# A short power behind GpSimd's scatters, and weight sums on other steps, in a cross-attention and mixture-of-experts kernel

## What was changed

Three things change. The 16 parts of the down weights are summed on other steps of the sweep: `SUMS_AT` begins with steps 7 and 9 and no longer holds 58 and 62, GpSimd's own sum stands one step later than ScalarE's part (except for step 9), and the loads' places and semaphores follow. GpSimd gets a new instruction, `rest`, a power of 2 elements per partition on a tile that nobody else reads; it stands behind the x1 scatters of the end of the sweep and behind the scatter of each block but the last, and it waits only for the rest before it. The norms, gaps and turned gaps of the last batch move in between the scatters at the end of the sweep. Last, `number` on VectorE writes the row numbers by `scalar_tensor_tensor` with a tile of zeros, in place of `tensor_scalar`.

```diff
--- before.py
+++ after.py
@@ -74,8 +74,10 @@
 
 WARM = 44, 12
 
-SUMS_AT = sorted([*range(TB * 2 + 3, B, TB), B - 6, B - 2])
+SUMS_AT = [TB + 3, TB * 2 + 1, *range(TB * 2 + 3, B, TB)]
 assert len(SUMS_AT) == 2 * E
+ADDED_AT = [t + 1 if t % TB == TB - 1 else t for t in SUMS_AT]
+WEIGHTS_AT = [max(t - 6, TB + 1 + i) for i, t in enumerate(SUMS_AT)]
 TICKS = 2 * NQ + 3
 TALLY, EARLY_TABLE = TB * BA + 4, TB * BA + 10
 RANKED, SHARED, PACE, TABLE, SKIP = 1, 5, 3, 27, 34
@@ -128,7 +130,7 @@
         ident = const_sb[:, IDENT:IDENT + P]
         before, after, ones, tile_of = sb("before", [P], BF16), sb("after", [P], BF16), sb("ones", [P], BF16), sb("tile_of", [B], BF16)
         base = sb("base", [2 * E], BF16)
-        nhalf = sb("nhalf", [2, TB])
+        nhalf, pause = sb("nhalf", [2, TB]), sb("pause", [2, 2])
         pad, zeros = sb("pad", [ZW]), sb("zeros", [S])
         t1 = sb("t1", [2, KG])
         z_own = sb("z_own", [RO, ZW])
@@ -186,10 +188,10 @@
 
         x_loaded = [sem(f"x_loaded{i}") for i in range(RX)]
         cc_loaded = [sem(f"cc_loaded{i}") for i in range(RC)]
-        const_loaded, g_loaded, wg_loaded, dn_loaded, dn_hi_ready, dn_low_left, dn_ready = map(
-            sem, ("const_loaded", "g_loaded", "wg_loaded", "dn_loaded", "dn_hi_ready", "dn_low_left", "dn_ready"))
-        mask_loaded = sem("mask_loaded")
-        set_up, ones_set, pad_set, before_ready = sem("set_up"), sem("ones_set"), sem("pad_set"), sem("before_ready")
+        const_loaded, g_loaded, wg_loaded, dn_hi_ready, dn_low_left, dn_ready = map(
+            sem, ("const_loaded", "g_loaded", "wg_loaded", "dn_hi_ready", "dn_low_left", "dn_ready"))
+        mask_loaded, dn_loaded = sem("mask_loaded"), [sem(f"dn_loaded{i}") for i in range(4)]
+        rested, set_up, ones_set, pad_set, before_ready = sem("rested"), sem("set_up"), sem("ones_set"), sem("pad_set"), sem("before_ready")
         st1_done, mv1_ready, early_step, norm_step, xn_ready = map(sem, ("st1_done", "mv1_ready", "early_step", "norm_step", "xn_ready"))
         x_stats, x1_stats, moment, x_scale_ready, x_norm_ready = map(sem, ("x_stats", "x1_stats", "moment", "x_scale_ready", "x_norm_ready"))
         xT_done, xnT_ready, scores_done = map(sem, ("xT_done", "xnT_ready", "scores_done"))
@@ -297,9 +299,9 @@
                     if n == 10:
                         sp.wait_ge(pad_set, 2)
                     sp.dma_start(x1_rows[at:at + P, :], pad[:, D:ZW]).then_inc(padded[0], 16)
-                if n + 6 in SUMS_AT:
-                    i = SUMS_AT.index(n + 6)
-                    sp.dma_start(dn_part(i).bitcast(F32), dn[:, i % 2, i // 2, :]).then_inc(dn_loaded, 16)
+                if n in WEIGHTS_AT:
+                    i = WEIGHTS_AT.index(n)
+                    sp.dma_start(dn_part(i).bitcast(F32), dn[:, i % 2, i // 2, :]).then_inc(dn_loaded[i % 4], 16)
 
             def load_block(q):
                 k, at = divmod(q, NQ)
@@ -607,7 +609,7 @@
 
             def down_hi(i):
 
-                act.wait_ge(dn_loaded, 16 * (i + 1))
+                act.wait_ge(dn_loaded[i % 4], 16 * (i // 4 + 1))
                 if i >= 2:
                     act.wait_ge(dn_ready, i - 1)
                 act.activation(dn_hi[:, i % 2, :].bitcast(F32R), dn_part(i).bitcast(F32), ACT.Copy, scale=const_sb[:, SIGN:SIGN + 1]).then_inc(dn_hi_ready, 1)
@@ -873,7 +875,8 @@
 
             def number(m):
 
-                dve.tensor_scalar(xe[:, slots_of(m), TOKEN].bitcast(I32), const_sb[:, IDS:IDS + TB], float(TB * P * m), None, ALU.add).then_inc(token_ready, 1)
+                dve.scalar_tensor_tensor(out=xe[:, slots_of(m), TOKEN].bitcast(I32), in0=const_sb[:, IDS:IDS + TB], scalar=float(TB * P * m),
+                                         in1=zeros[:, 0:TB], op0=ALU.add, op1=ALU.add).then_inc(token_ready, 1)
 
             def centre_g():
                 dve.wait_ge(mean_done, 1)
@@ -1271,6 +1274,12 @@
                 pool.indirect_dma_start(out=x1_rows[:, :], out_offset=rows_at(row, ROW1), in_=row, in_offset=None,
                                         bounds_check=ROWS - 1, oob_is_err=False).then_inc(x1_scattered[m % (RE // TB)], 16)
 
+            def rest(i):
+
+                if i >= 1:
+                    pool.wait_ge(rested, i)
+                pool.tensor_tensor(pause[:, 1, :], pause[:, 0, :], nhalf[:, 0, 0:2], ALU.pow).then_inc(rested, 1)
+
             def down_parts(i):
 
                 pool.wait_ge(dn_low_left, i + 1)
@@ -1288,9 +1297,10 @@
 
             pool.memset(ones[:], 1.0).then_inc(ones_set, 1)
             pool.memset(nhalf[:], -0.5).then_inc(set_up, 1)
+            pool.memset(pause[:], 1.0).then_inc(set_up, 1)
             pool.memset(avg, 1.0 / D).then_inc(avg_set, 1)
             pool.memset(pad[:], 0.0).then_inc(pad_set, 1)
-            pool.wait_ge(set_up, 1)
+            pool.wait_ge(set_up, 2)
             for i in range(len(early)):
                 early_norms(i)
             pool.wait_ge(pad_set, 1)
@@ -1309,17 +1319,25 @@
                 if in_sweep(t, 7) and (t - 7) % TB == 0:
                     gaps((t - 7) // TB)
                     turn_gaps((t - 7) // TB)
-                if t in SUMS_AT:
-                    down_parts(SUMS_AT.index(t))
-            for n in range(SWEEP - 10, B - TB):
-                scatter_x1(n)
+                if t in ADDED_AT:
+                    down_parts(ADDED_AT.index(t))
+            last = range(SWEEP - 10, B - TB)
+            scatter_x1(last[0])
             norms(NB - 1)
+            scatter_x1(last[1])
             gaps(NB - 1)
             turn_gaps(NB - 1)
+            rests = iter(range(2 * NQ + 2 * TB))
+            for n in last[2:]:
+                scatter_x1(n)
+                rest(next(rests))
             for q in range(2 * NQ):
                 scatter_block(q)
+                if q + 1 < 2 * NQ:
+                    rest(next(rests))
                 if q % 3 == 2 and q // 3 in range(TB):
                     scatter_x1(B - TB + q // 3)
+                    rest(next(rests))
 
 
 def kernel(x, ctx_2048, mask_BxS2_bk0, L0_ffn_G, L0_ffn_gate_w, L0_ffn_up_w, L0_ffn_down_w, L0_ffn_lora_A, L0_ffn_lora_B):
```

## What the kernel has to compute

```python
x = x + xattn(layernorm(x), ctx_2048, mask)      # 64 sequences of 128 rows, 512 features
x = x + ffn(layernorm(x))

def ffn(x):                                      # E = 8 experts, F = 64, top 2, low rank 16
    scores = softmax(einsum('bsh,he->bse', x, G))
    value, indices = top_k(scores, 2)
    w = einsum('bsk,bske->bse', value, one_hot(indices, E))
    gated = silu(einsum('bsh,efh->bsef', x, gate_w)) * einsum('bsh,efh->bsef', x, up_w)
    out = einsum('bsef,bse,ehf->bsh', gated, w, down_w)
    lr = einsum('bsh,erh->bser', x, lora_A)
    return out + einsum('bser,bse,ehr->bsh', lr, w, lora_B)
```

## Baseline

| | |
|---|---|
| Median of 3 runs | 533.34 us (533.24 to 533.75) |
| Profiled execution, its own time | 531.13 us |
| Its span | 529.3 us, mean granted TensorE clock 0.989 |
| TensorE busy | 498.9 us (94%) |
| VectorE busy | 469.5 us (89%) |
| ScalarE busy | 344.8 us (65%) |
| GpSimd busy | 281.4 us (53%), 381 instructions |
| Chain that ended last, by engine | TensorE 79%, VectorE 6%, issue 5%, GpSimd 1% |
| HBM traffic | 114.04 MB read, 78.73 MB written |

### Profiler output for the unedited kernel

The page is one execution under the profiler, slowest core; times in us unless marked ns, Lnnn a source line. Parts: engine busy times, 40 slices in busy tenths (PEclk is TensorE's granted clock), DMA queues, the critical chain, the costliest instruction groups (busy, mean ns, idle before and its releaser), DMA issues.

```text
span 529.3 us, 16151 instructions
## 1 busy us (share of the span) xinstructions
PE 498.9 (94%) x4040; PEld 437.9 (83%) x4040; DVE 469.5 (89%) x1883; ACT 344.8 (65%) x927; POOL 281.4 (53%) x381
## 2 busy tenths in 40 slices
PE   8999999999999998698899999999999999999984
PEld 7887888888887876586779899988999999999972
DVE  5899999999999995568898999888999999999885
ACT  4787888778887785557677777777444444444441
POOL 4236776677776676544444445444444454444434
PEclk9999999999999998999999999999999999999998
DMA  8999999999999989999997999968999999999822
GB/s 320 392 321 343 403 402 402 405 393 403 405 402 402 381 287 342 389 320 338 344 352 279 362 387 383 347 231 280 418 414 415 418 415 417 414 415 414 342 114 81
DMA packets 65608, 189.10 MB, mean 357 GB/s; under 512 B 9583, under 2 KB 9711, under 8 KB 65521
## 3 DMA queue, kind: packets, MB, share of 16 engines
q1 hardware_dynamic: 44352, 120.20, 60.7%
q0 software_dynamic: 20800, 67.65, 32.5%
q10 hardware_dynamic: 368, 0.22, 0.1%
HBM read 114.04 MB, written 78.73 MB: 364 GB/s over the span
## 4 chain that ended last, share of the span: by engine, by line
PE 79%; DVE 6%; issue 5%; ACT 1%; another core or an unknown queue 1%; POOL 1%; POOLq 0%; DVEq 0%; ACTq 0%
PE bank L519 12%; PE rd L519 12%; PE bank L497 11%; PE bank L370 7%; PE rd L535 7%; PE rd L536 6%; PE rd L383 5%; PE rd L410 4%; PE bank L349 4%; PE rd L411 4%; PE rd L526 3%; PE rd L390 1%; PE bank L403 1%; PE bank L366 1%
## 5 line engine op out<-in xcount | busy, mean ns | idle before, releaser
L674 ACT COPY hT<-bank 128x512 f32<-128x512 f32 x140 | 82.1, 586 | 55.3 <-PE bank L497 50.4
L1271 POOL DMA_INDIRECT x_rows<-xe x64 | 64.6, 1009 | 45.6 <-DVE xe L797 26.8
L519 PE MATMUL bank<-wg_sb,hT 128*128 x560 | 80.4, 287 | 2.6 <-ACT hT L674 2.2
L370 PE MATMUL bank<-cc_sb,xnT 128*128 128x136 f32 x512 | 81.2, 288 | 0.0
L519 PE MATMUL rd<-wg_sb,hT 128*128 x560 | 81.1, 288 | 0.0
L519 PEld LDWEIGHTS bank<-wg_sb,hT 128*128 128x128 f32 x560 | 72.6, 190 | 3.1 <-issue 3.1
L519 PEld LDWEIGHTS rd<-wg_sb,hT 128*128 128x128 f32 x560 | 73.6, 192 | 0.1
L535 PE MATMUL rd<-dn_a,ggT_a 128*128 x140 | 67.2, 480 | 4.8 <-issue 2.6
L370 PEld LDWEIGHTS bank<-cc_sb,xnT 128*128 128x128 f32 x512 | 69.3, 193 | 0.3
L1286 POOL DMA_INDIRECT out_x<-z_shared x41 | 39.9, 973 | 42.8 <-issue 29.5
L1163 DVE SCALAR_TENSOR_TENSOR z_shared<-rd,z_shared 128x512 f32<-128x512 f32 x77 | 57.6, 749 | 1.9 <-PE rd L536 0.2
(11 more groups left out here) (171 smaller groups left out, 1189.0 us busy)
## 6 DMA issues: line engine op xcount, KB each, us to landing
cc_sb<-in_cc SPq DMA_DIRECT2D x64, 532.0 KB
z_shared<-z_rows SPq DMA_DIRECT2D x41, 516.0 KB
x_sb<-in_x SPq DMA_DIRECT2D x64, 256.0 KB
z_own<-z_rows SPq DMA_DIRECT2D x29, 516.0 KB
z_shared<-x_rows SPq DMA_DIRECT2D x36, 260.0 KB
z_own<-x_rows SPq DMA_DIRECT2D x34, 260.0 KB
z_rows<-pad SPq DMA_DIRECT2D x8, 516.0 KB
wg_sb<-in_wg SPq DMA_DIRECT2D x8, 288.0 KB
```

The lines of the kernel that those rows point to most:

```text
L370: mm = pe.matmul(sc_ps[:, 0:S + E], xnT[:, n % 2, k, :], by_feature(n, k, S + E), start=False, stop=(k == KD - 1))
L519: mm = pe.matmul(gu_ps[q % 2][:, 0:GU], hT[:, q % 2, k, :], wg_flat[:, bass.ds(at + k * GU, GU)], start=(k == 0), stop=(k == KD - 1))
L674: act.copy(hT[:, q % 2, :, :], hT_ps[q % 2][:].rearrange("p (k s) -> p k s", k=KD)).then_inc(hT_ready, 1)
L1271: pool.indirect_dma_start(out=x1_rows[:, :], out_offset=rows_at(row, ROW1), in_=row, in_offset=None, bounds_check=ROWS - 1, oob_is_err=Fal ...
```

## A guess before measuring

TensorE was taken to bound the two expert passes, with GpSimd following and last to work at the end. The sum was 533.3 + 1.0 + 0.5 - 1.5 - 0.5 = 532.8 us, range 529.5 to 536.5.

## Measured

Run time went down by 0.93%.

The changed kernel took 527.58 us in the median of 10 runs (525.14 to 529.38), beside 532.69 us for the kernel before in 10 runs (529.13 to 533.75). The ratio is 0.9907, with a 95% interval of 0.9879 to 0.9935: 0.9% faster, some 5 us. The predicted time of 532.8 us was 5 us too high, and its range began at 529.5 us. The profiled execution took 526.53 us, with a span of 524.7 us.

A forecast was written before the change was run, and what follows sets the result against it.

The forecast's parts named there:

- Scatters that no longer follow each other at once save 0.5 us: At ticks 2 to 11, scatters no longer directly behind one another may save their neighbours 0.5 us.
- Moving the sums of down weights gains about 1 us in all: In the sweep: 1.5 us off its last steps, 0.3 of that for the norms, against 0.5 us for earlier loads.
- The two-tensor form of the row numbers' write costs nothing that the path sees: VectorE's write of the row numbers in the sweep: the new form adds nothing to the time.
- The rests fit, a scatter with its rest takes 1.88 us: In the two passes: 1.9 to 2.0 us are left per scatter, so rests fill GpSimd's waiting with almost nothing over.
- The tail gets 1.0 us longer: At the end: with rests the last three scatters start at 522.45, 524.33 and 526.2 us, plus 1.0 us.
- a backlog that lasts: After a hold-up GpSimd catches up only at 1.88 us per scatter: 4 us over 140 ticks, 537.5 us; slower had 0.33.

## Review

### Why the prediction was right in its direction and wrong in its size

The main cause of the gain is the distance that the rests put between GpSimd's scatters in the two passes. With the rests taken out of the changed kernel it took 534.8 us, slower than the kernel before (ratio 1.0059); with the rests alone on the kernel before it took 527.0 us (0.9905), as much as the whole change (0.9907).

That the direction came out right is in part luck: of the forecast of 0.5 us in all, 1.0 us was to come from the sweep, which in fact lost time, and without that term I would have forecast a slower kernel.

**"Scatters that no longer follow each other at once save 0.5 us."** This is the step that failed: the effect was named, but its size, which I had worked out from no row, was missed by a factor of about twenty. From the first block's result to the last the passes took 298.1 us before, 286.5 us after, 296.3 us with the change but without rests and 288.6 us with the rests alone. I had placed the saving at ticks 2 to 11 only. The first 16 blocks do show it best, as the last four scatters of sweep rows stand among their own scatters there:

| first 16 blocks | us |
|---|---|
| kernel before | 42.4 |
| whole change without rests | 40.9 |
| two kernels on another chip whose first pass is that of before | 39.2, 39.5 |
| one add (0.21 us) behind each scatter | 39.9 |
| power (0.75 us) behind each scatter, four kernels | 35.7, 36.2, 36.4, 36.8 |
| power behind the first 16 only | 35.8 |
| three adds (0.76 us) | 35.9 |

The length of the rest decides and not the operation. What scatters close behind one another do is seen in the changed kernel without rests, timeline, lines of GpSimd, TensorE and ScalarE:

```profile
250.41 0.96 POOL L1292 DMA_INDIRECT z_rows<-z_own  x1 [1.87 <-DVE z_own L1166]
...
251.68 0.98 POOL L1274 DMA_INDIRECT x_rows<-xe  x1 [0.30 <-issue]
...
252.85 1.15 PE L521 MATMUL rd<-wg_sb,hT 128*128 x8
...
253.24 0.96 POOL L1292 DMA_INDIRECT z_rows<-z_shared  x1 [0.58 <-issue]
...
254.85 0.22 ACT L682 ACTIVATE th<-rd 128x64 f32<-128x64 f32 x1 [1.22 <-PE rd L521]
```

Three scatters start within 2.9 us. ScalarE's tanh needs TensorE's eight gate matmuls, which end at 254.00 us by the profile, where such ends are modelled. In undisturbed ticks the tanh starts 0.04 us after that end, here 0.85 us after it. ScalarE is not what is late: in the trace TensorE's signal comes 0.02 us before the tanh. So TensorE's matmuls or their signal were held up, and ScalarE and VectorE waited for them in turn.

This is regular over all traces. Call a tanh late when it starts more than 0.1 us after the modelled end of its matmuls. Wherever ScalarE had stood idle before a late tanh, TensorE's signal is recorded 0.02 us ahead of it; where not, ScalarE was still busy, mostly in the tick behind such a case. In the five kernels that keep all scatters of the passes 1.9 us or more apart no tanh from block 2 to the last is late. In the kernel before twelve are, nine of them by 0.7 to 2.0 us, all nine in or right behind a place where three scatters start within 3 us. With rests behind the first 16 blocks only, none was late until the rests ended; then five scatters came 1.3 us apart, the tanh was 3.4 us late, and two steps lost 5.2 us. With scatters held back into pairs in the second pass, 24 of its tanhs were late, by 7.3 us in all, when the two of a pair started 1.28 us apart, and none when a power between them put them 1.92 us apart. It is not the power as such: with three adds in place of the power behind every scatter of the kernel before, no tanh was late either. So the distance is a cause. GpSimd's own standstill is hardly one: in the changed kernel it stood for 1.99 us at 490.6 us, in the kernel before for 3.31 us at 495 us, but only in the latter did scatters then follow 1.3 us apart, and only there was the tanh late, by 1.8 us.

The size goes with how many follow each other and not with their bytes. A pair cost 0.1 to 0.6 us, three or four 0.6 to 2.0 us at nearly every such place, in the first pass (260 and 516 KB each) and in the second (256 KB each). The pairs of the second pass lost 0.11 us each between its first and last result. Why GpSimd's scatters hold up TensorE or its signal stays open. The gain was 0.95% on one chip and 0.6% on another, with intervals that overlap.

**"Moving the sums of down weights gains about 1 us in all."** The sign was wrong. The change without its rests is 0.6% slower than the kernel before. In the sweep tile 56 came 7.2 us later, though with the sums where they had been it came at the old time. The sums' new step puts them beside VectorE's write of the row numbers, and that write then waits for the end of the sum: 0.89 us in most cases, in place of 0.14 us, 13 times, in a stretch where VectorE is busy for 155.5 of 160 us. Up to tile 56 the writes took 7.2 us longer in all, the whole loss. I counted GpSimd's and ScalarE's work and the DMA, and did not look at what VectorE does at the same moment. The last steps of the sweep did get shorter, as forecast, by 3.1 us from tile 56 to 63 (20.5 us in the four kernels with the new sweep, 22.0 to 23.9 us in the seven with the old one). What of this is due to the sums and what to the moved norms was not separated. The norms also stand between the last scatters of sweep rows now: in the seven old ones several of these start 1.3 us apart, and the tanhs of the first two blocks start 1.1 to 4.2 us after the end of their matmuls, in the four new ones the usual 0.04 us. "SBUF — State Buffer" of the Trainium skill, section "Who interferes with whom", says that of a VectorE instruction with two SBUF inputs, or in a mode that takes both ports, and a GpSimd instruction that reads SBUF, the second "fully blocks" until the first has finished. The trace agrees in eleven of the 13 cases: the sum began first, and the write ends within 0.04 us of it. In the other two the write began 0.5 and 0.2 us ahead of the sum and still ended with it, which the page does not explain. The old form has one SBUF input and waited as well; no trace shows in which mode it ran.

**"The two-tensor form of the row numbers' write costs nothing that the path sees."** Right as far as the form goes: with the old form put back the changed kernel took 526.7 us and not 527.6 us, within the noise, and both forms mostly take 0.83 to 0.91 us beside a sum and 0.13 to 0.19 us away from one (once 0.35 us).

**"The rests fit, a scatter with its rest takes 1.88 us."** Close, and the margin was even thinner: 1.99 us against a tick of 2.0 us. With a rest of three adds, which made it 2.31 us, the kernel took 43 us more than without rests.

**"The tail gets 1.0 us longer."** It got 3.5 us longer. I took GpSimd to be on time when the last blocks came. It was not: after its standstill of 2 us at 490.6 us it could not catch up with rests of 0.75 us, and the last scatter started 4.7 us after the last result was ready, 1.2 us before. The risk that I had named, a backlog that lasts, did come, and cost no more than this as far as the traces show: the blocks of the second pass came 2.0 us apart in spite of it.

**The sum.** I had put the passes at -0.5 us, the sweep at -1.0 us and the tail at +1.0 us. The traces made -11.7, +3.5 (at the first block's result) and +3.5 us of them.

### What to carry to other kernels

Where one engine issues transfers at will, look at the distances between them and not only at their sum: a queue that runs off its backlog at full speed can hold up engines that have nothing to do with it (here three or more scatters 1.3 us apart, and TensorE), and a pacing instruction of a good length can be worth more than its engine's time. Work out that length from the tick: a round just under the tick is free in the middle, a round 0.3 us over it costs that on every tick, and behind the last block pacing only adds to the tail. When an engine seems to stand, look for when the signal that it waits for was given: the one that stands may not be the one that is late. Before moving an elementwise instruction of GpSimd, read which VectorE instructions run in its new window, since a 4-element write there may wait for all of it.

### What the runs showed of the hardware that I had not expected

- A VectorE write of 128x4 beside a GpSimd sum of 128x512 (1.28 us) took 0.89 us in either form, and 1.81 us where it began 0.5 us ahead of the sum (204.19 to 206.00 us, the sum from 204.69 to 205.97 us); alone, or beside a scatter, it took 0.13 to 0.19 us.
- When GpSimd is behind, a scatter starts 0.30 us after another one ends, 0.19 us after a power, 0.16 us after one add of the same shape, and 0.53 us after the last of three adds. The power itself took 0.73 to 0.83 us for 2 elements per partition, the add 0.20 to 0.31 us.
- ScalarE's tanh starts 0.04 us after the modelled end of TensorE's gate matmuls. Where three or four scatters of GpSimd started 1.3 to 1.7 us apart it started 0.6 to 2.0 us late at nearly every place, and where five did 3.4 us late, because TensorE's signal came late, though the scatters and the matmuls touch none of each other's data. In the kernels with scatters 1.9 us or more apart it was never more than 0.06 us after that end from block 2 on.
